# The first 512 rows in two passes of 256, gathers without memsets, and one simulated time line for the order of work

### What is the reference?

```python
e = jnp.stack([tbl_0[ids[:, 0]], ..., tbl_39[ids[:, 39]]], axis=1)   # 2048 x 40 x 64
viW = jnp.einsum('bpd,pde->bpe', e[:, i_idx], W)                     # 780 pairs i < j, W[p] is 64 x 64
z = jnp.einsum('bpe,bpe->bp', viW, e[:, j_idx])                      # 2048 x 780
h = jnp.concatenate([z, dense_ctx], axis=1)                          # 16 dense columns more
h = jnp.maximum(h @ W_top1 + b_top1, 0.0)                            # 796 -> 512
h = jnp.maximum(h @ W_top2 + b_top2, 0.0)                            # 512 -> 256
y = h @ W_top3                                                       # 256 -> 1
```

### What does the change do?

The first 512 rows are done in two passes of 256 rows over all pairs, each of which loads the weights; the other three groups stay as passes of 512. In a pass of 256 a pair takes four gathers, and an "a" unit holds two products side by side (256 columns each in each bank); its matmuls take 64 columns of weights each and not 32, so that a unit keeps its 8 matmuls (of 256 columns). A reduction still has eight matmuls for four products' halves, now 256 columns long, so the first 512 rows have twice as many. The "d" units come in another place. The memset before a gather is gone; marks remain from the third group on. The order of all engines now comes from one simulated time line with modelled durations, in which each engine takes the next ready step; in the passes of 256 it also chooses between "a" and "b" units and who does the row sums, and in the others a "b" unit follows each 1.86 "a" units and every sixth row sum is GpSimd's, as before. The MLP steps of a group are 24 units apart in the next one (10 before).

```diff
-SIZES = (512, 512, 512, 512)
-GROUPS = len(SIZES)
-GB = max(SIZES)
...
+SIZES = (256, 256, 512, 512, 512)
+GROUP_OF = (0, 0, 1, 2, 3)
...
+ITEMS = [GB // _s for _s in SIZES]
...
+        out += {12: [("d", 16), ("d", 12)], 4: [("d", 8), ("d", 4)], 0: [("d", 0)]}.get(k, [])
...
+def a_units(p):
+
+    step = ITEMS[p]
+    return [("a", tuple(A_ITEMS[i:i + step])) for i in range(0, A_COUNT, step)]
...
+MLP_FIRST, MLP_APART = 8, 24
+B_FIRST, B_APART, B_POOL = 3, 1.86, 6
+GATHER_US, GATHER_RUN_US, POOL_SUM_US = 1.62, 1.28, 3.9
...
+        if ITEMS[p] == 1:
+            if more_b and (a >= B_FIRST + B_APART * b or not more_a):
+                return [(p, B_UNITS[p][b], "pool" if (b + 1) % B_POOL == 0 else "act")]
+            return [(p, A_UNITS[p][a], None)]
+        out = [(p, A_UNITS[p][a], None)] if more_a else []
+        return out + ([(p, B_UNITS[p][b], "b")] if more_b else [])
...
+            order = 2 if self.dve_load(now) < 1.3 else 4
+            if unit[0] == "b" and ITEMS[p] == 2:
+                by = "act" if self.act_load(now) < 4.5 else "dve"
+                a, b = len(self.a_at) - A0[p], len(self.b_at) - B0[p]
+                ahead = b / len(B_UNITS[p]) > a / len(A_UNITS[p])
+                order += 0.5 if ahead else -0.5
+                order += 0.8 if by == "dve" else 0
...
+        elif step[0] == "red":
+            took = 0.858 * SIZES[step[1]] / GB
...
-                        elif (m, t, f) > (0, 0, 0):
-                            rests += 1
-                            pool.memset(rest[:, :] if m >= PAIRS else rest[:, :P128], 0.0).then_inc(rested, 1)
-                            pool.wait_ge(rested, rests)
...
+                if mark:
+                    engine, count = mark
+                    pool.wait_ge({"main": main_done, "red": red_done, "mlp": mlp_done}[engine], count)
...
+                    for item, to in columns(q, unit):
+                        c, at = PLAN.w_of[x][item]
+                        pe.wait_ge(wf_loaded[c % W_SLOTS], 16 * (c // W_SLOTS + 1))
+                        width = 32 * ITEMS[q]
+                        for lo in range(0, P128, width):
+                            out = slice(lo, lo + width)
+                            for b in range(2):
+                                rows = slice(D * b, D * b + D)
...
+                                last = pe.matmul(Ups[out, slot, bank, to:to + size],
+                                                 wf[rows, c % W_SLOTS, at + lo:at + lo + width],
+                                                 V[rows, v_slot(g, pair), COL0[q]:COL0[q] + size],
+                                                 start=True, stop=True)
```

More of the change, by code:

```diff
@@ L4 @@
 from contextlib import ExitStack
+from itertools import accumulate
 B, F, D, DENSE = 2048, 40, 64, 16
@@ L8 @@
 P128 = 128
-SIZES = (512, 512, 512, 512)
-GROUPS = len(SIZES)
-GB = max(SIZES)
-FIRST_ROW = [sum(SIZES[:_g]) for _g in range(GROUPS)]
+GB = 512
+GROUPS = B // GB
+SIZES = (256, 256, 512, 512, 512)
+GROUP_OF = (0, 0, 1, 2, 3)
+PASSES = len(SIZES)
+FIRST_ROW = [0, *accumulate(SIZES)][:PASSES]
+COL0 = [_r % GB for _r in FIRST_ROW]
 TILES = [_s // P128 for _s in SIZES]
+TILE0 = [_c // P128 for _c in COL0]
+ITEMS = [GB // _s for _s in SIZES]
+OPENING = [GROUP_OF.index(_g) for _g in range(GROUPS)]
+CLOSING = [PASSES - 1 - GROUP_OF[::-1].index(_g) for _g in range(GROUPS)]
 PAIRS = F // 2
@@ L18 @@
 B_PAIRS = 2 * B_ROWS * 2 * JP
[L21 to L64, removed]
-    return out
@@ L68, in group_units @@
[L68 to L82, removed]
@@ L85, with item_order @@
[L85 to L93, removed]
+def item_order():
+    out = []
+    for k in reversed(range(PAIRS)):
+        out += [("a", k, jp) for jp in range((J0 if k < B_ROWS else PAIRS) - 1, k, -1)]
+        out += {12: [("d", 16), ("d", 12)], 4: [("d", 8), ("d", 4)], 0: [("d", 0)]}.get(k, [])
+    return out
@@ L94 @@
+A_ITEMS = item_order()
 A_COUNT = len(A_ITEMS)
 QUADS = (A_COUNT + 1) // 2
-D_AT = [_n for _n in range(TOTAL) if UNITS[_n][1][0] == "d"]
 PART = 32
@@ L102 @@
 DENSE_ROW = 16
-RAMP_SUMS = [_act for _u, _act in ramp_units(A_ITEMS, [_u for _u in GROUP_UNITS[0] if _u[0] == "b"]) if _u[0] == "b"]
-B0 = [sum(B_ROWS * _t for _t in TILES[:_g]) for _g in range(GROUPS + 1)]
+U_SLOTS, P_SLOTS, PB_SLOTS, STAGE_SLOTS = 3, 8, 3, 4
+MLP_STEPS = N1 // P128 + N2 // P128 + 1
+W_COLS, WB_COLS = 2 * D, 2 * JP * D
+CHUNK, W_SLOTS = 10 * W_COLS, 3
 def z_part(q):
@@ L143, in strip_ends, with b_units, quad_of, quads_before @@
     return x + 1 in PART_ENDS
+def a_units(p):
+    step = ITEMS[p]
+    return [("a", tuple(A_ITEMS[i:i + step])) for i in range(0, A_COUNT, step)]
+def b_units(p):
+    return [("b", k, TILE0[p] + t) for k in reversed(range(B_ROWS)) for t in range(TILES[p])]
+A_UNITS = [a_units(_p) for _p in range(PASSES)]
+B_UNITS = [b_units(_p) for _p in range(PASSES)]
+A0 = [0, *accumulate(len(_u) for _u in A_UNITS)]
+B0 = [0, *accumulate(len(_u) for _u in B_UNITS)]
+U0 = [_a + _b for _a, _b in zip(A0, B0)]
+TOTAL = U0[-1]
+GATHERS = [2 * _t for _t in TILES]
+def quad_of(p, at):
+    return p * QUADS + at * ITEMS[p] // 2
+QUAD_OF = [quad_of(_p, _a) for _p in range(PASSES) for _a in range(len(A_UNITS[_p]))]
+def quads_before(a):
+    return QUAD_OF[a - P_SLOTS] + 1 if a >= P_SLOTS else 0
+def quad_units(p, x):
+    if ITEMS[p] == 2:
+        return [A0[p] + x]
+    return [A0[p] + a for a in range(2 * x, min(2 * x + 2, A_COUNT))]
+def is_d(unit):
+    return unit[0] == "a" and unit[1][0][0] == "d"
+def lowest_pair(unit):
+    return unit[1] if unit[0] == "b" else min(item[1] for item in unit[1])
 def unit_pairs(item):
@@ L189 @@
[L189 to L209, removed]
@@ L212 @@
[L212 to L230, removed]
@@ L233, in gathers @@
-def gathers(m):
-    return 2 * TILES[m // PAIRS]
 def stage_index(m):
-    g, r = divmod(m, PAIRS)
-    return g * (PAIRS - JP) + r - JP
+    p, r = divmod(m, PAIRS)
+    return p * (PAIRS - JP) + r - JP
 def ring_count(m):
-    g, r = divmod(m, PAIRS)
+    p, r = divmod(m, PAIRS)
     if r < JP:
-        return sum(gathers(x * PAIRS + r) for x in range(g + 1))
-    return sum(gathers(x) for x in range(m + 1)
+        return sum(GATHERS[x] for x in range(p + 1))
+    return sum(GATHERS[x // PAIRS] for x in range(m + 1)
@@ L392 @@
+J_DONE = [max(A0[_p] + _i for _i, _u in enumerate(A_UNITS[_p]) if any(
+    _it[-1] >= J0 or _it[0] == "d" and _it[1] + 3 >= J0 for _it in _u[1])) for _p in range(PASSES)]
+PLAN = Timeline().run()
+PE_STEPS, ACT_STEPS, DVE_STEPS, POOL_STEPS = PLAN.pe, PLAN.act, PLAN.dve, PLAN.pool
+UNITS, A_AT, B_AT, B_BY = PLAN.units, PLAN.a_at, PLAN.b_at, PLAN.b_by
+A_INDEX = {_n: _a for _a, _n in enumerate(A_AT)}
+B_INDEX = {_n: _b for _b, _n in enumerate(B_AT)}
+D_AT = PLAN.mixes
 U_USES = [s for s in PE_STEPS if s[0] != "red"]
@@ L408, with sums_by, weight_sets @@
-ACT_STEPS = act_order()
 Z_STEPS = [s for s in ACT_STEPS if s[0] in ("z", "zb")]
 Z_COUNT = {s: n + 1 for n, s in enumerate(Z_STEPS)}
-Z0_BEFORE = {quad_units(_g * QUADS + PART_ENDS[0] - 1)[-1] + LAG + 1: _g for _g in range(GROUPS)}
+def sums_by(engine, i):
+    return sum(by == engine for by in B_BY[:i])
+def weight_sets():
+    chunks = [[c for c, q in enumerate(PLAN.chunk_of) if q == p] for p in range(PASSES)]
+    layouts = [set() for _ in range(PASSES)]
+    for (p, _), items in zip(UNITS, PLAN.w_of):
+        layouts[p] |= {(item, c - chunks[p][0], at) for item, (c, at) in items.items()}
+    first = [layouts.index(layout) for layout in layouts]
+    start, at = {}, 0
+    for p in sorted(set(first)):
+        start[p] = at
+        at += len(chunks[p])
+    source = [start[first[p]] + x for p in range(PASSES) for x in range(len(chunks[p]))]
+    return chunks, {p: layouts[p] for p in start}, start, source, at
@@ L414, in z0_tile, with columns @@
+W_CHUNKS, W_LAYOUTS, W_START, W_SOURCE, W_TOTAL = weight_sets()
+W_LAST = {}
+for _n, (_p, _u) in enumerate(UNITS):
+    for _c, _ in PLAN.w_of[_n].values():
+        W_LAST[_c] = _n
+DENSE_AT = {W_CHUNKS[CLOSING[_g]][4]: _g for _g in range(GROUPS)}
+def columns(p, unit):
+    g = GROUP_OF[p]
+    items = sorted(unit[1], key=lambda item: v_slot(g, item[-1]))
+    return [(item, SIZES[p] * n) for n, item in enumerate(items)]
 def z0_tile(g):
@@ L421, in z_tiles, with z_ready @@
     return (ZB_TILE, ZB_TILE + 1) if step[0] == "zb" else (2 * step[2] - 1, 2 * step[2])
+def z_ready(g):
+    counts = {}
+    for s in Z_STEPS:
+        if (s[1] if s[0] == "zb" else GROUP_OF[s[1]]) == g:
+            for k in z_tiles(s):
+                counts[k] = Z_COUNT[s]
+    return sorted(counts.items(), key=lambda x: x[1])
 def build(nc, ids, tables, dense_t, w_units, w1, b1, w2, b2, w3, y):
@@ L510, in _ @@
             sp.dma_start(idx[:, :, :], ids).then_inc(idx_loaded, 16)
-            for c, (group, load) in enumerate(CHUNKS):
+            for c, x in enumerate(W_SOURCE):
                 if c == W_SLOTS:
@@ L522, in _ @@
```

(141 more changed lines are left out.)

698 lines of the change are left out of this document (433 added, 265 removed).

### What did one profiled run look like?

One profiled execution on the slowest core, in us unless ns is written; L12 is line 12 of the kernel. 1 busy time (PEld: TensorE's weight loads), 2 busy tenths in 40 slices (PEclk: granted clock), 3 DMA queues, 4 the chain that ended last, 5 costly groups with the idle time before them and its releaser, 6 DMA issues.

```text
span 1206.2 us, 45492 instructions
## 1 busy us (share of the span) xinstructions
PE 1115.8 (93%) x17376; PEld 404.0 (33%) x17376; DVE 924.0 (77%) x801; ACT 928.0 (77%) x6893; POOL 738.5 (61%) x934
## 2 busy tenths in 40 slices
PE   0458899999999999999999999989999999999999
PEld 0112333333333333333343333323333333333333
DVE  0258899999975778999977579979986657989970
ACT  0158778988666789999957588989967777999971
POOL 7887776555577766766757656756666666632100
PEclk9989999999999999999999999999999999999999
DMA  5122222332322213223223122223231212322100
GB/s 173 25 69 70 72 72 69 89 83 54 91 58 65 65 44 87 65 67 104 69 66 85 45 62 77 76 54 91 65 86 43 82 44 62 89 57 68 55 16 0
DMA packets 34200, 81.81 MB, mean 68 GB/s; under 512 B 12144, under 2 KB 12672, under 8 KB 33856
## 3 DMA queue, kind: packets, MB, share of 16 engines
q1 hardware_dynamic: 13472, 57.88, 15.2%
q0 software_dynamic: 20480, 21.01, 9.6%
q10 hardware_dynamic: 32, 0.01, 0.0%
HBM read 78.84 MB, written 0.01 MB: 65 GB/s over the span
## 4 chain that ended last, share of the span: by engine, by line
PE 62%; ACT 19%; DVE 7%; issue 7%; POOL 5%; DMA 0%; ACTq 0%; DVEq 0%
PE Ups L762 25%; ACT PB L599 17%; PE Zps L782 13%; PE Ups L755 11%; PE Ups L804 8%; DVE P L698 4%; DVE PB L687 3%; POOL VN L579 3%; PE Ups L741 2%; PE Ups L811 2%; ACT P L618 1%; POOL stage L579 1%; ACT V L611 1%; POOL rest L576 1%; DVE zB L669 1%
## 5 line engine op out<-in xcount | busy, mean ns | idle before, releaser
L599 ACT ACTIVATE PB<-PB 128x64 f32<-128x64 f32 x3344 | 800.8, 243 | 84.1 <-DVE PB L687 81.0
L698 DVE TENSOR_TENSOR P<-Ups,V 128x1024 f32<-128x1024 f32 x504 | 599.8, 1217 | 202.4 <-PE Ups L762 200.7
L579 POOL DMA_INDIRECT stage<-tbl,idx x512 | 483.6, 945 | 262.4 <-PE Ups L762 89.3
L599 ACT ACTIVATION_READ_ACCUMULATOR PB<-PB 128x1 f32 x3344 | 631.0, 189 | 0.0
L762 PE MATMUL Ups<-V,wf 64*32 64x512 f32 x8384 | 541.3, 598 | 24.2 <-ACT V L611 16.5
L687 DVE TENSOR_TENSOR PB<-Ups,VN 128x1024 f32<-128x1024 f32 x256 | 311.7, 1219 | 41.6 <-PE Ups L755 34.7
L755 PE MATMUL Ups<-wf,V 64*32 64x512 f32 x4096 | 277.9, 597 | 10.4 <-ACT V L611 7.9
L782 PE MATMUL Zps<-P,sel 64*32 64x512 f32 x4192 | 284.2, 593 | 0.0
L762 PEld LDWEIGHTS Ups<-V,wf 64*32 64x32 f32 x8384 | 153.0, 107 | 307.5 <-issue 183.1
L579 POOL DMA_INDIRECT VN<-tbl,idx x128 | 121.1, 946 | 72.5 <-PE Ups L762 30.4
L556 POOL TENSOR_TENSOR PB<-PB 128x512 f32<-128x512 f32 (+4 forms) x160 | 97.5, 609 | 71.8 <-DVE PB L687 61.1
(11 more groups left out here) (25 smaller groups left out, 135.2 us busy)
## 6 DMA issues: line engine op xcount, KB each, us to landing
wf<-w_units SPq DMA_DIRECT2D x84, 640.0 KB, 4.1
stage<-tbl,idx POOLq DMA_INDIRECT x512
VN<-tbl,idx POOLq DMA_INDIRECT x128
w1s<-w SPq DMA_DIRECT2D x1, 1792.0 KB, 12.1
w2s<-w SPq DMA_DIRECT2D x1, 512.0 KB, 12.4
idx<-ids SPq DMA_DIRECT2D x1, 320.0 KB, 2.8
z<-dense_t SPq DMA_DIRECT2D x4, 32.0 KB, 3.8
y<-z ACTq DMA_DIRECT2D x4, 2.0 KB
```

The lines of the kernel that those rows point to most:

```text
L579: pool.indirect_dma_start(out=natural_rows(m, t)[:, D * f:D * f + D], out_offset=None, in_=tables[field][:, :], in_offset=bass.IndirectOff ...
L599: last = act.activation(p, p, ACT.Copy, accum_out=zB[:, t, at:at + 1])
L698: dve.tensor_tensor(p, Ups[:, slot, :, :rows], v, ALU.mult).then_inc(mul_done, 1)
```

### How long did it take before?

| | before |
|---|---|
| median of 3 runs | 1209.46 us (1208.11 to 1210.8) |
| profiled execution | 1207.97 us, span 1206.2 us |
| mean granted TensorE clock | 0.993 of full speed |
| PE busy | 1115.8 us (93%) |
| VectorE busy | 924.0 us (77%) |
| ScalarE busy | 928.0 us (77%) |
| GpSimd busy | 738.5 us (61%) |

### Did it help?

Change in run time: -1.3%.

The changed kernel took 1192.73 us (1190.32 to 1194.26, 6 runs) against 1208.21 for the one before: a ratio of 0.9867, with a 95% interval of 0.9853 to 0.9881. The medians are 15.5 us apart. The profiled execution took 1193.61 us and has a span of 1191.8 us.

What follows compares the result with a forecast made beforehand. The first quarter was taken as bound by arrival of embeddings, with VectorE's work behind it: first group 284 us against 318, 34 us earlier, less 4 to 6 us for clock, waits and schedule, giving 1,181 us (1,162 to 1,203).

Steps and rivals of the forecast that it cites:

- the sum: First 512 rows: pair arrival plus remaining VectorE work, of about 250 us, at the worst pair; 318 us before, 284 after.
- The gathers follow each other faster, and the start fills: First 512 rows: without the memset gathers follow every 0.95 + 0.27 us, not 1.44; a pair lands every 4.9 us.
- VectorE was named as the limit of the first 512 rows: First 512 rows: VectorE has about 250 us of multiplications and row sums; its and PE's work hardly grows.
- The 20 more transposes: Passes of 256 rows: 20 more small transposes and copies come in, beside the critical engine; no size given.
- The first group was to end 34 us sooner, at 284 us: First 512 rows: first pass ends at 159 us, the second adds 125; 284 us against 318 before.
- The clock was to cost something: Whole kernel: 4 to 6 us taken off the gain for clock, waits on weights and a schedule from modelled times.
- The later groups were to give or lose a few microseconds: Groups after the first 512 rows: PE bound before and after; a new order can give or lose a few microseconds.
- The way to slower: First group: 66 more reductions of 0.86 us add 57 us of PE, kernel about 1,230 us; slower given 0.10.

Runs made afterwards that it cites:

- the slowest start: Changed kernel with one pass of 512 rows in the first group and a memset before each gather of the first 512 rows; 1212.88 us, ratio 1.0037.

### Why was the prediction right in direction and range, and too large in size?

The kernel was forecast at 1,181 us (1,162 to 1,203) and took 1192.73: faster, by 15.5 us and not by 27. Of the 14.4 us between the profiled executions 8.0 lie in the first 512 rows, for which 34 were forecast, and 6.4 in the rest, for which none was counted. The main cause of the gain in the first rows is that the gathers come faster: the kernel before with only its memsets taken out ends these rows at 322.3 us, a kernel with one pass of 512 rows, the new order and no memsets at 322.4, and the changed kernel at 322.9. The main cause in the rest is the new order. The two passes of 256 gave nothing on top, because what they won, TensorE lost again at changes of tile shape. The time is inside the range because losses that the sum didn't have (changes of shape, marks) and a gain that it didn't have (the later groups) partly cancel. That is luck in part.

**The gathers follow each other faster, and the start fills.** Right. Without the memset a gather comes every 1.25 us (1.22 forecast, 1.44 before). Taking only the memsets out of the kernel before gave 9 us (1199.02 us), all in the first 512 rows. A memset before each of the 160 gathers of these rows in the changed kernel cost 6 us (1198.64 us).

**VectorE was named as the limit of the first 512 rows, and TensorE's work was said to hardly grow.** This step failed, and it is the main cause of the missing time. TensorE's busy time up to the end of these rows grew from 261.5 to 290.6 us, while VectorE's stayed at 243.8 and 243.4; it was the larger of the two already before. With two products side by side the product matmuls take 64 x 64 tiles of the array while reductions and "b" units stay at 64 x 32. Wherever TensorE goes from one shape to the other it takes about 0.16 us more: a unit 1.02 us in place of 0.86, a reduction 0.59 in place of 0.43. The order has 177 such changes in the first 512 rows, 177 x 0.165 = 29 us, and TensorE was busy 239.13 of the 240 us from 60 to 300 us, as this row of the kernel after shows (columns: stretch, its length, busy us of TensorE, its weight loads, VectorE, ScalarE, GpSimd, then the granted clock, DMA share and GB/s):

```profile
60.00:300.00 240.00, 239.13 (x4586) 107.98 (x4578) 201.75 (x172) 205.81 (x1560) 172.96 (x184) 1.00 0.44 126
```

The same stretch with weights taken 32 columns at a time, so that all products and reductions have one shape:

```profile
60.00:300.00 240.00, 233.59 (x6800) 145.62 (x6788) 208.98 (x180) 215.16 (x1635) 178.45 (x191) 1.00 0.47 132
```

It has 2,214 matmul instructions more in this stretch and still gets more VectorE work done; that kernel took 1179.04 us, 14 us less, and ended the first 512 rows at 308.2 us, not 322.9. The other way round, 64 columns in the later groups too, with as many columns and fewer instructions, took 1262.04 us, 69 us more for 507 changes more. The Trainium skill, in "TensorEngine Tiling (Array Packing)" under Key Properties, says that changing the tiling mode, and not just the tile, drains the engine. The traces agree: at a change the next weights are loaded late, after a pause of 0.39 to 0.84 us, and the price is 0.14 us (by the total of the kernel with 507 changes more) to 0.165 us (by the distance of the loads).

The 20 more transposes, said to lie beside the critical engine, lie on it: they are TensorE's work, in two more changes of shape each. What they cost was not measured by itself.

**The first group was to end 34 us sooner, at 284 us.** It ended at 322.9 us, 8 us sooner than before (330.9). The sum was short from the start: for the kernel before it gave 318 us, called about where the trace has it, and the trace has 330.9. With one pass of 512 rows, the same way of ordering and no memsets the group ended at 322.4: what the faster arrival of 256-row passes won was given back whole by the changes of shape. With the changes of shape removed it is 308.2, so the two passes are worth 14 us there (5 us in the whole kernel, 1179.04 against 1184.36, because the rest is longer). The other 24 us to the forecast are mostly TensorE's too. In that kernel it was busy 269.1 of the 308.2 us, and busy only 30.3 of the first 60. With 30 us lost at the start and 269 us of work the group can't end before 299 us in that kernel (an estimate from these numbers); a sum with VectorE alone in it says 284. The last 9 us are later pauses of TensorE.

**The clock was to cost something in the 4 to 6 us taken off.** It cost nothing against the kernel before: the mean granted clock is 0.994 after and 0.993 before. The low stretch only moved, from 60 to 120 us (0.83 and 0.94) to 30 to 60 us (0.83).

**The later groups were to give or lose a few microseconds.** Too little was said here. From the end of the first 512 rows to the end the kernel before takes 875.3 us, the changed one 868.9, and the same way of ordering with one pass 858.2. Without memsets the kernel before keeps its 875.0. So the new order is worth up to 17 us in groups that seemed saturated at 98%, where the old page had TensorE busy 264.64 of 270 us. It came together with other places for the "d" units and the MLP steps, and no run separates these. The changed kernel kept only 6 of the 17 us because its gathers from the third group on wait for marks of TensorE's progress, and most pairs are planned to land less than a microsecond ahead of their use, so they are late when anything slips. Without those waits it took 1181.16 us and 857.0 us for the rest. Why the marks hurt the kernel with two passes (11 us) and not the one with one (1.5 us) was not shown. The kernel's own time line has the first 512 rows done at 290 us when the chip takes 322.9, with one pass 318 us when the chip takes 322.4; that is a possible reason only. The kernel of one tile shape speaks against it as the whole reason: its first rows slip less (308.2 us against the planned 290), and yet TensorE waits longer for gathered pairs in the later groups, 13.4 us against 9.2.

**The way to slower: reductions of 256 columns that do not shrink, 57 us more and about 1,230 us.** It had the right place and the wrong reason. A reduction took 0.59 us where half the columns need 0.43, and not the 0.86 of that sum. The excess isn't due to the number of instructions: with one shape the same reduction takes 0.44 us.

In one line: faster gathers 9 us, the new order up to 17 us, two passes of one shape 14 us, against changes of tile shape 14 us and marks 11 us; 15.5 us were measured. These parts were taken in different kernels and needn't add up.

### What carries over to other kernels?

Keep the tile shape of TensorE the same across steps that alternate. Here the wider tile saved instructions and no time, and where steps of two shapes took turns each change cost about 0.16 us of an engine that had just become the limit. Look for it in the distance between the starts of weight loads; a busy share of 100% hides it. When a wait is removed, add up the work of every engine in the stretch, not only that of the one that was busy last. And if gathers are paced by a planned order, compare the plan with the trace: margins of under a microsecond cost this kernel 11 us.

### What did the runs show of the hardware?

A change between 64 x 64 and 64 x 32 tiles costs 0.14 to 0.165 us with float32 matmuls, the same for matmuls of 256 columns (a reduction 0.59 us in place of 0.43) and of 512 (a step 1.02 us in place of 0.86). A reduction in front of a 128 x 128 transpose takes 0.60 us, so that change costs as much.

Matmuls of 64 rows, 32 columns and 256 elements need no more time per column than longer ones or wider tiles: in the kernel of one shape a unit and its reduction together, 24 matmuls in 48 matmul instructions and 48 weight loads, take 1.30 us, where the columns need 0.86 + 0.43.

Indirect gathers of 128 rows of 256 bytes follow each other every 1.25 us, 0.94 of it busy, and every 1.44 us with a memset of 128 columns and a wait between them.

In the sparse start the granted clock falls below full speed in some stretches: 0.83 from 60 to 90 us in the kernel before (TensorE busy 17.47 of 30 us, after 14.70 of 30), 0.73 in the slowest start (busy 16.84, after 14.25). These are means between the two levels of 1.2 and 2.4 GHz. In the kernel before it is back at 1.00 (2.4 GHz) from 120 us on, with TensorE busy 25.76 of 30 us. The rows give no simple rule: from 30 to 60 us, busy 14.70 of 30, the clock of the kernel before was 1.00, and in the slowest one it was 0.90 from 180 to 210 us with TensorE busy 29.53, after a stretch with 24.71.
